# Norms moved behind the products in a four-layer cross-attention kernel

## The diff under test

- Layer 1: the MLP's first products take the transposed sums, times `postnorm_w` alone. The inverse root is spread over the partitions by a product with the identity (`bc`), copied to SBUF, and multiplied on VectorE to each product before the gelu. `x + out_b` is summed ahead on GpSimd.
- Roots: `vareps` on VectorE, a square root on ScalarE, a reciprocal on VectorE. Three `table` steps in front of them and three behind them run a small activation of the function that comes next.
- Layers 2 and 3: gamma is multiplied ahead of the root, and beta with the position codes is added in one pass. The query product takes these unnormalised features without a turn; its weights are made `gq * W - column mean`, `W.T @ bq` is its bias, and the root is multiplied on behind it. Transposes serve for the statistics alone. The normalised residual (`ql`) is computed during the attention.
- End of layer 3: the output product comes out with features on the partitions; the FFN's first products take the sums, and the root of their layer norm is multiplied on behind them. The second product is split into three parts and a fourth (`f5a`, `f5`).
- All five orders of work are new.

```diff
 # TensorE
             elif kind == "1.yt":
-                q.wait_ge("dve.f2", "1.f2")
+                q.wait_ge("dve.f1", "1.f1", 1)
...
+            elif kind == "1.bc":
+                q.wait_ge("dve.rstd", "1.rstd")
+                b, = q.banks_read(st)
+                for tt in range(2):
+                    x = e.matmul(PS[:, b, tt * 128:tt * 128 + 128], sm1[:, 2 + tt:3 + tt].broadcast_to([128, 128]), ident[:, :], start=True, stop=True,
+                                 skip_group_check=True)
+                x.then_inc(q.sem("pe.bc", st), 1)
...
+            if kind == "3.qp":
+                return ([(l3.wq[:, c, n * 128:n * 128 + 128], l2.X[:, c, :]) for c in range(2)], bqw[:, n:n + 1], 512,
+                        16, (l3.Q, ), slice(8 * n, 8 * n + 8), slice(0, 512), 0)
...
             elif kind == "3.f4":
-                q.wait_ge("w3f", "3.wf")
-                q.wait_ge("act.f3", "3.f3", 2)
-                b, = q.banks_read(st)
-                products(q, PS[:, b, :], [(t.w1[:, c, n * 128:n * 128 + 128], t.HT[:, c, :]) for c in range(2)]).then_inc(q.sem("pe.lin", st), 1)
+                q.wait_ge("dve.wc", "3.wc", 1)
+                q.wait_ge("dve.f1", "3.f1", 1)
+                b, = q.banks_read(st)
+                products(q, PS[:, b, :], [(t.w1[:, c, n * 128:n * 128 + 128], t.RT[:, c, :]) for c in range(2)]).then_inc(q.sem("pe.lin", st), 1)
 # ScalarE
+            elif what in ("root", "qroot"):
+                w = 4 if y == "3" else 2
+                q.wait_ge("dve.eps", kind[:-4] + "eps")
+                e.activation(root[:, 0:w], vareps[:, 0:w], ACT.Sqrt).then_inc(q.sem("act.root", st), 1)
+            elif what == "table":
+                q.wait_ge("pool.start", "0.start")
+                e.activation(hot[:, :], ident[:, 0:1], (ACT.Gelu_apprx_tanh, ACT.Exp, ACT.Gelu)[int(y) - 1] if n else ACT.Sqrt)
...
             elif kind == "1.fc1":
-                q.wait_ge("pe.lin", *st)
+                q.wait_ge("dve.scaled", *st)
                 for k in range(2):
                     o = 2 * n + k
-                    x = e.activation(t.H1[:, o, :], PS[:, COUNTS.bank[st][0], 256 * k:256 * k + 256], ACT.Gelu_apprx_tanh, bias=col["mb1"][:, o:o + 1])
+                    x = e.activation(t.H1[:, o, :], t.H1[:, o, :], ACT.Gelu_apprx_tanh, bias=col["mb1"][:, o:o + 1])
 # VectorE
             elif kind == "1.f1":
-                q.wait_ge("rows", "0.rowsload")
+                q.wait_ge("pool.lato", "1.lato", n)
                 q.wait_ge("pe.lin", *st)
-                q.next_needs(e.tensor_tensor(t.Y[:, n, :], PS[:, bank, :], LAT[:, n, :], ALU.add))
-                e.tensor_tensor(t.Y[:, n, :], t.Y[:, n, :], ob1[:, :], ALU.add).then_inc(q.sem("dve.f1", st), 1)
...
+                e.tensor_tensor(t.Y[:, n, :], PS[:, bank, :], t.LATO[:, n, :], ALU.add).then_inc(q.sem("dve.f1", st), 1)
...
+            elif kind == "1.fc1":
+                q.wait_ge("pe.lin", *st)
+                q.wait_ge("act.bc", "1.bc")
+                e.tensor_tensor(t.H1[:, 2 * n:2 * n + 2, :], PS[:, bank, :].rearrange("p (a b) -> p a b", a=2),
+                                t.RB[:, None, :].broadcast_to([128, 2, 256]), ALU.mult).then_inc(q.sem("dve.scaled", st), 1)
...
             elif kind == "2.f3":
                 x = t.X[:, n, :]
                 q.wait_ge("dve.rstd", "2.rstd")
-                q.wait_ge("rows2", "2.rowsload")
-                q.next_needs(e.tensor_scalar(x, x, mv[:, n, 0:1], rs[:, n:n + 1], ALU.subtract, ALU.mult))
-                q.next_needs(e.tensor_tensor(x, x, t.g[:, :], ALU.mult))
-                e.tensor_tensor(x, x, t.be[:, :], ALU.add).then_inc(q.sem("dve.f3", st), 1)
+                q.wait_ge("dve.f2", "2.f2", n)
+                q.wait_ge("pool.pb", "3.pb")
+                e.scalar_tensor_tensor(out=x, in0=x, scalar=rs[:, n:n + 1], in1=l3.PB[:, n, :], op0=ALU.mult, op1=ALU.add
+                                       ).then_inc(q.sem("dve.f3", st), 1)
...
+                if kind == "3.qp":
+                    q.wait_ge("act.bc", "3.bc", 0)
+                    q.wait_ge("dve.wb", "3.wb", 0)
+                    q.wait_ge("pe.proj", *st)
+                    e.tensor_tensor(F[i][:, 0:w], PS[:, bank, 0:w], t.RB[0][:, :], ALU.mult).then_inc(q.sem("dve.scaled", st), 1)
...
+            elif kind == "3.f4":
+                q.wait_ge("pe.lin", *st)
+                q.wait_ge("act.bc", "3.bc", 2)
+                e.tensor_tensor(t.G[:, n, :], PS[:, bank, :], t.RB[2][:, :], ALU.mult).then_inc(q.sem("dve.scaled", st), 1)
```

More of the change, by code:

```diff
@@ L24 @@
[L24 to L28, removed]
@@ new lines @@
+        3.norm 1 0, 3.sc 2 13-14, 3.vals 2 1, 3.sc 2 15, 3.sc 3 0, 3.vals 2 2, 3.sc 3 1-2, 3.vals 2 3, 3.sc 3 3,
+        3.wb 1 0, 3.sc 3 4, 3.turned 2 0, 3.sc 3 5, 3.vals 3 0, 3.sc 3 6-7, 3.norm 2 0, 3.sc 3 8-9, 3.vals 3 1,
+        3.sc 3 10-15, 3.vals 3 2-3, 3.turned 3 0, 3.norm 3 0, 3.put 3 0, 3.f1 0 0, 3.f1 1 0, 3.f3 0 0, 3.f3 1 0,
+        3.f4 0 0, 3.f4 1 0, 3.bc 2 0, 3.f4 2 0, 3.f4 3 0, 3.f5a 0 0, 3.f5 0 0, 3.f5a 1 0, 3.f5 1 0""",
+    "act": """
+        0.start 0 0, 0.proj 0 0-1, 0.proj 1 0, 0.x 0 0, 0.proj 1 1, 0.turn 0 0, 1.kctx 0 0, 0.sc 0 0-9, 0.turn 1 0,
+        0.sc 0 10-11, 0.x 0 1, 0.sc 0 12-15, 0.sc 1 0-2, 0.out 0 0, 0.sc 1 3-4, 1.kctx 1 0, 0.sc 1 5-7, 0.turn 2 0,
+        0.sc 1 8-15, 0.sc 2 0-4, 0.out 1 0, 0.sc 2 5-6, 1.kctx 2 0, 0.sc 2 7-11, 0.turn 3 0, 0.sc 2 12-15, 0.f3 0 0,
+        0.sc 3 0-1, 0.sq 0 0, 0.sc 3 2, 0.out 2 0, 0.sc 3 3, 1.kctx 3 0, 0.sc 3 4-15, 0.out 3 0, 1.lat 0 0, 0.put 3 0,
+        0.f3 1 0, 0.sq 1 0, 1.lat 1 0, 1.klat 0 0, 1.q 0 0, 1.q 1 0, 1.klat 1 0, 1.klat 2 0, 1.turn 0 0, 1.q 2 0,
+        1.klat 3 0, 1.sc 0 0-2, 1.q 3 0, 1.turn 1 0, 1.sc 0 3-7, 1.sc 1 0-3, 1.turn 2 0, 1.sc 1 4, 1.out 0 0,
+        1.sc 1 5-7, 1.sc 2 0-3, 1.turn 3 0, 1.out 1 0, 1.sc 2 4-7, 1.sc 3 0-2, 1.out 2 0, 1.sc 3 3-7, 1.table 0 0,
+        1.out 3 0, 1.f1b 0 0, 1.f1b 1 0, 1.root 0 0, 1.table 1 0, 1.yt 0 0, 1.bc 0 0, 1.fc1 0 0, 3.ktr 0 0, 1.fc1 1 0,
+        3.ktr 1 0, 1.fc1 2 0, 1.fc1 3 0, 2.k 0 0, 1.fc1 4 0, 1.fc1 5 0, 3.proj 0 1, 1.fc1 6 0, 1.fc1 7 0, 3.proj 1 1,
+        2.xt 0 0, 2.xt 1 0, 2.q 0 0, 2.q 1 0, 2.q 2 0, 2.turn 0 0, 2.q 3 0, 3.wc 0 0, 2.sc 0 0-4, 2.turn 1 0,
+        2.sc 0 5-7, 2.sc 1 0, 2.out 0 0, 2.sc 1 1-4, 2.turn 2 0, 2.sc 1 5-7, 2.sc 2 0, 2.out 1 0, 2.sc 2 1-4,
+        2.turn 3 0, 2.sc 2 5-7, 2.sc 3 0, 2.out 2 0, 2.sc 3 1-7, 2.table 0 0, 2.out 3 0, 2.put 3 0, 2.root 0 0,
+        3.qroot 0 0, 2.table 1 0, 3.bc 0 0, 3.qp 0 0, 3.qp 1 0, 3.turn 0 0, 3.sc 0 0-9, 3.turn 1 0, 3.sc 0 10-15,
+        3.sc 1 0-3, 3.bc 1 0, 3.sc 1 4, 3.out 0 0, 3.sc 1 5-11, 3.turn 2 0, 3.sc 1 12-15, 3.sc 2 0-7, 3.out 1 0,
+        3.sc 2 8-10, 3.turn 3 0, 3.sc 2 11-14, 3.wc 1 0, 3.sc 2 15, 3.sc 3 0-2, 3.out 2 0, 3.sc 3 3-15, 3.table 0 0,
+        3.out 3 0, 3.ql 0 0, 3.ql 1 0, 3.put 3 0, 3.root 0 0, 3.table 1 0, 3.bc 2 0, 3.f4 0 0, 3.f4 1 0, 3.f4 2 0,
+        3.f4 3 0""",
@@ new lines @@
+    "sp": """
+        0.start 0 0, 0.load 0 0, 0.ones 0 0, 0.proj 0 0-1, 0.mask 0 0, 0.proj 1 0, 0.turn 0 0, 0.proj 1 1, 0.turn 1 0,
+        0.turn 2 0, 1.onesk 0 0, 0.move 0 0, 1.kctx 0 0, 0.move 1 0, 0.turn 3 0, 1.kctx 1 0, 0.move 2 0, 1.kctx 2 0,
+        1.kctx 3 0, 1.onesq 0 0, 1.mask 0 0, 1.w1 0 0, 1.klat 0 0, 1.q 0 0, 1.klat 1 0, 1.q 1 0, 1.turn 0 0, 1.q 2 0,
+        1.klat 2 0, 1.klat 3 0, 1.turn 1 0, 1.q 3 0, 1.turn 2 0, 1.w2a 0 0, 1.turn 3 0, 2.w 0 0, 3.w 0 0, 2.mask 0 0,
+        1.w2b 0 0, 3.proj 0 1, 2.onesq 0 0, 2.k 0 0, 3.wf 0 0, 2.onesk 0 0, 3.proj 1 1, 2.q 0 0, 3.onesq 0 0, 2.q 1 0,
+        2.turn 0 0, 2.q 2 0, 2.turn 1 0, 2.q 3 0, 2.turn 2 0, 2.move 0 0, 2.rowsload 0 0, 2.turn 3 0, 3.onesk 0 0,
+        2.move 1 0, 3.post 0 0, 2.move 2 0, 3.qp 0 0, 3.turn 0 0, 3.qp 1 0, 3.turn 1 0, 3.turn 2 0, 3.move 0 0,
+        3.turn 3 0, 3.move 1 0, 3.move 2 0, 3.f5 0 0, 3.f5 1 0""",
@@ L153 @@
     RAISES |= {y + ".turned": ["pe.turned", "dve.rec"], y + ".norm": ["pe.norm", "dve.norm"]}
-PROJ = ("0.proj", "1.kctx", "1.klat", "1.q", "2.k", "2.q", "3.proj")
+ROOTS = {"1.eps": "1.rstd", "2.eps": "2.rstd", "3.qeps": "3.qrstd", "3.eps": "3.rstd"}
+for y, z in ROOTS.items():
+    RAISES |= {y: ["dve.eps"], z[:-4] + "root": ["act.root"], z: ["dve.rstd"]}
+PROJ = ("0.proj", "1.kctx", "1.klat", "1.q", "2.k", "2.q", "3.proj", "3.qp")
 for y in PROJ:
     RAISES[y] = ["pe.proj", "act.part0", "dve.rest", "dve.part1", "dve.part2"]
+RAISES["3.qp"] = ["pe.proj", "dve.scaled", "act.part0", "dve.rest", "dve.part1", "dve.part2"]
 MOVES = {
@@ L332, in build_program @@
         ident, identb, ones = small("ident", [128, 128]), small("identb", [128, 128], bf16), small("ones", [128, 32])
-        magic = small("magic", [128, 3, 8])
+        magic, hot = small("magic", [128, 3, 8]), small("hot", [128, 1])
+        bqw, b1w, mr = small("bqw", [128, 2]), small("b1w", [128, 4]), small("mr", [128, 4])
+        vareps, root = small("vareps", [128, 4]), small("root", [128, 4])
```

(167 more changed lines are left out.)

287 lines of the change are left out of this document (139 added, 148 removed), and 9 rows, old and new, of tables (FILLS, MOVES).

## The program it belongs to

```
L0: x = instance_norm(x) * std + mean          # attention statistics, 16 heads, 512 keys
L1: a = attention(x, concat(c, x)) @ out_w + out_b + x
    y = a * rsqrt(mean(a*a, -1) + 1e-6) * postnorm_w
    x = gelu_tanh(y @ mlp_w1 + b1) @ mlp_w2 + b2 + x      # 512 -> 2048 -> 512
L2: a = attention(x, c) @ Wo + bo + x
    x = (a - mu) * rsqrt(var + 1e-6) * gamma + beta
L3: q  = layer_norm((x + pos).T, gq, bq)       # 512 tokens, 256 features
    kv = layer_norm((c + pos).T, gkv, bkv)
    r = attention(q @ Wq, kv @ Wk, kv @ Wv) @ Wo + q
    h = gelu(layer_norm(r, gf, bf) @ W1 + b1) @ W2 + b2   # 256 -> 512 -> 256
    out = (h + r).T
```

## The kernel as it stood

| what | value |
|---|---|
| median of 3 runs | 494.3 us (493.9 to 497.27) |
| the profiled execution, its span | 493.84 us, 492.0 us |
| PE busy (share of the span) | 406.8 us (83%) |
| DVE busy | 269.6 us (55%) |
| ACT busy | 170.8 us (35%) |
| the chain that ended last, by engine | PE 66%, DVE 16%, DMA 6%, ACT 5% |
| PE busy, granted clock from 366 to 390 us | 11.56 us, 0.57 |
| PE busy, granted clock from 455 to 482 us | 20.14 us, 0.81 |
| an inverse root on VectorE in the chain, e.g. | 359.09 to 361.44 us |

### One profiled run, no edit

One profiled execution on the slowest core, in us unless ns is written; L12 is line 12 of the kernel. 1 busy time (PEld: TensorE's weight loads), 2 busy tenths in 40 slices (PEclk: granted clock), 3 DMA queues, 4 the chain that ended last, 5 costly groups with the idle time before them and its releaser, 6 DMA issues.

```text
span 492.0 us, 5797 instructions; the slowest of 8 cores (485.1 to 492.0 us)
## 1 busy us (share of the span) xinstructions
PE 406.8 (83%) x2130; PEld 192.5 (39%) x2130; DVE 269.6 (55%) x561; ACT 170.8 (35%) x309; POOL 69.5 (14%) x90
## 2 busy tenths in 40 slices
PE   3397999978899999799999777888824679998687
PEld 1143332322366664487744642333312112332442
DVE  0578698735359872606002689766273788740511
ACT  1103366764312564232011123237101017777131
POOL 1305000002032455000013600000000100021000
PEclk9869899989999999999999967689975659999959
DMA  6786101216043519890013621000000210010001
GB/s 165 164 240 151 33 22 35 56 34 215 8 118 97 176 48 337 258 276 1 0 55 94 202 66 33 2 12 18 12 0 1 85 44 2 1 34 23 0 1 43
DMA packets 32272, 38.89 MB, mean 79 GB/s; under 512 B 4252, under 2 KB 22932, under 8 KB 32116
## 3 DMA queue, kind: packets, MB, share of 16 engines
q1 hardware_dynamic: 28164, 27.44, 19.3%
q0 software_dynamic: 3264, 10.29, 7.5%
q10 hardware_dynamic: 816, 0.79, 0.5%
HBM read 22.84 MB, written 0.52 MB: 47 GB/s over the span
## 4 chain that ended last, share of the span: by engine, by line
PE 66%; DVE 16%; DMA 6%; ACT 5%; issue 3%; SPq 2%; POOL 1%; DVEq 0%; ACTq 0%
PE PS L413 20%; PE PS L603 9%; PE PS L687 6%; PE PS L568 5%; PE PS L541 4%; PE PS L619 3%; DVE M L965 3%; PE PS L418 3%; PE PS L660 2%; ACT P L812 2%; DMA w_v_w<-in_v_w 2%; PE PS L573 2%; PE PS L633 2%; DVE JK L959 2%; PE PS L582 1%
## 5 line engine op out<-in xcount | busy, mean ns | idle before, releaser
L812 ACT ACTIVATE P<-PS 128x512 f32<-128x512 f32 x168 | 93.8, 596 | 57.0 <-PE PS L568 38.4
L965 DVE TENSOR_REDUCE M<-PS 128x2 f32<-128x1024 f32 x80 | 95.0, 1217 | 18.7 <-PE PS L541 14.2
L541 PE MATMUL PS<-K,Q 97*128 97x512 bf16 (+1 forms) x128 | 45.2, 454 | 16.5 <-DMA K<-T 7.9
L603 PE MATMUL PS<-P,V 128*32 128x512 f32 (+1 forms) x448 | 55.3, 580 | 1.3 <-ACT P L812 1.2
L568 PE MATMUL PS<-Q,K 100*128 100x512 bf16 (+1 forms) x128 | 44.3, 393 | 5.0 <-DMA Q<-MT 2.5
L1003 DVE RECIPROCAL SS<-PS 128x512 f32<-128x512 f32 (+1 forms) x8 | 20.5, 2556 | 17.6 <-PE PS L619 17.6
L568 PEld LDWEIGHTS PS<-Q,K 100*128 100x128 bf16 (+1 forms) x128 | 11.2, 98 | 48.2 <-ACT P L812 35.4
L959 DVE CUSTOM_DVE_ANT_0 JK<-PS,MK 128x256 f32<-128x256 f32 x64 | 27.1, 423 | 3.8 <-PE PS L551 1.9
L413 PE MATMUL PS<-YT,w_mlp_w 128*128 128x256 f32 x128 | 28.1, 380 | 1.2 <-ACT YT L854 1.2
L778 ACT ACTIVATE T<-PS,cols 128x256 bf16<-128x256 f32 (+1 forms) x21 | 10.8, 513 | 52.0 <-PE PS L413 51.6
L541 PEld LDWEIGHTS PS<-K,Q 97*128 97x128 bf16 (+1 forms) x128 | 11.5, 106 | 43.4 <-DVE M L965 16.8
(11 more groups left out here) (203 smaller groups left out, 604.5 us busy)
## 6 DMA issues: line engine op xcount, KB each, us to landing
w_mlp_w<-in_mlp_w SPq DMA_DIRECT2D x4, 1024.0 KB, 9.9
Q<-T SPq DMA_DIRECT2D x16, 128.0 KB, 3.1
K<-T SPq DMA_DIRECT2D x16, 128.0 KB, 3.2
w_mlp_w2a<-in_mlp_w SPq DMA_DIRECT2D x1, 2048.0 KB, 9.3
w_mlp_w2b<-in_mlp_w SPq DMA_DIRECT2D x1, 2048.0 KB, 12.8
KA<-T SPq DMA_DIRECT2D x24, 64.0 KB, 2.0
kept_rows<-in_rows POOLq DMA_DIRECT2D x1, 1216.0 KB, 10.8
Q<-T POOLq DMA_DIRECT2D x8, 128.0 KB, 2.6
```

The lines of the kernel that those rows point to most:

```text
L541: x = e.matmul(PS[:, b, :], t.Q[0:rows_, hd, qt * 128:qt * 128 + 128], t.K[0:rows_, hd, :], start=True, stop=True)
L603: x = e.matmul(PS[32 * m:32 * m + 32, 6, 0:w], lhs, rhs, start=(j == 0), stop=(j == (1 if y == "2" else 3)), tile_position=(0, 32 * m), sk ...
L812: e.activation(to, x, ACT.Exp, scale=t.scale).then_inc(q.sem("act.exp", st), 1)
L965: x = e.tensor_reduce(m[:, qt, 2 * h:2 * h + 2], PS[:, b0:b1 + 1, :], AX.X, ALU.max)
```

## Forecast, written ahead of the run

The prediction took TensorE to bound nearly all of the chain, waiting for norms around the change. Gains of 4.5, 12 and 6.5 us, together 23 us, gave 471 us, range 461 to 481.

## On the chip

Change in run time: -4.5%.

The changed kernel is faster: the ratio of its time to that of the kernel before is 0.9546, with a 95% interval of 0.9485 to 0.9606; the runs compared took 472.0, 472.8 and 473.2 us against 494 before. In other runs of most kernels here some cores are granted 0.81 of TensorE's clock for long stretches, and those runs take some 485 us or more; they stay out of the comparisons, and of an experiment with such cores only the other cores' lengths are used.

A forecast was written before the change was run, and what follows sets the result against it.

The forecast's parts named there:

- nearly all of the chain was TensorE's: Whole kernel: the chain that ends last is nearly all TensorE, which waits for norms around the change.
- The second layer's MLP: Second layer's sums to first MLP product: two of four passes and the root leave the path, about 4.5 us gained.
- The step that took the whole root off this path: Second layer, ahead of the MLP: the whole root leaves the path; products start at about 205.3 instead of 209.84.
- From the third layer to the last softmax: Third layer's first pass to last layer's scores: roots, passes, normalisation, transposes and query products go, 12 us gained.
- it took the query products (3.80 us before) off the path: Last layer's start: 3.80 us of query products run beside the statistics; four statistics and two small roots remain.
- The end: Last output product to the end: half of the FFN's first product runs during the statistics, 6.5 us gained.
- the 2 us for scaling and gelu: End of the kernel, FFN: scaling and gelu add about 2 us, within the 6.5 us gain.
- The softmax behind keeps its length: Last attention, behind the query's parts: the softmax was to take as long as before.
- The orders elsewhere: Outside the three paths: new orders, with table switches and TensorE's clock, move the time some microseconds either way.
- The feared stop of VectorE ahead of the fourth MLP product: VectorE waits for last layer's weights, TensorE stops 12 us, new orders cost 16: 499 us; chance slower 0.03.

## Looking back

### Why the prediction came out in sum, and where it missed

**The main cause: the three norm chains between layers on which TensorE waited are shorter, by 4.3, 12.0 and 8.8 us, some 25 us together, while all else nearly cancels and the total is 24.0 us (means of the 8 cores).** The time fell from 494 us to between 472 and 473 us, ratio 0.9546. That the new orders of work were the cause instead is excluded for the head: with the old orders there, the kernel still took 475.0 us and kept all three short gaps.

The forecast opened with a reading that was wrong, that nearly all of the chain was TensorE's: it was 66% before. No term of its sum rests on that.

**The second layer's MLP: forecast 4.5 us, measured 4.3.** The size was right, the reason only in part. With the norm ahead of the MLP again (and the PSUM banks kept), the gap is 6.0 us on most cores, against 5.0 now and 9.2 before. So putting the root behind the products is worth 1.0 us of it; the same roots taken on VectorE cost 1.5 us. The rest is read from the two chains and was not put back: a pass saved in each half, and the copy of the turned sums, which ScalarE and VectorE now share (0.74 us in the chain instead of 1.58). The step that took the whole root off this path, but for ScalarE's squares and its square root, failed: ScalarE's table switch stood there too, 1.28 us in the chain ahead of the copy of the turned sums, and the sum had no term for it. The Trainium skill (ScalarE: Activation LUTs, "What ACT_TABLE_LOAD costs") has about 1,283 ns for that load; the trace agrees, 1.28 us. It adds a drain of some 1,380 ns; here ScalarE's next instruction starts 0.01 us behind the load, and the measurement decides.

On the slowest core this gap is 8.1 us: TensorE stood before the key product of the third layer until that layer's weights had landed (7.26 us behind their issue), with the MLP products queued behind it. Two cores had waited so before the change (gaps of 11.1 and 12.9 us). That, and a start of 29.0 us on this core where the mean is 25.9, is most of why the slowest core's time fell by 20.6 us and the mean of the cores by 24.0.

**From the third layer to the last softmax: forecast 12 us, measured 12.0.** This is the largest term. The two roots of this stretch cost 3.5 us when put back on VectorE, and query products that wait for the statistics 2.9 us. The other 5 to 6 us are the passes, the last statistics, the normalisation and the turn back that are no longer in the chain; they were read from the two chains and not put back one by one. One step of the forecast came out the other way round: it took the query products (3.80 us before) off the path and left the last statistics and their root on it. In the changed kernel the turns (1.97 us) and the query products (3.22 us) are on the path, and the statistics' root is ready 0.9 us before they end. That the sum was still 12 is in part luck. The granted clock was 0.50 in both kernels while these products ran or began (362 to 382 us before, 346 to 352 now, core 1), so little was gained there.

**The end: forecast 6.5 us, measured 8.8.** Two terms were mis-sized. The FFN's first products were taken at a mixture of clocks. Before, VectorE worked on passes, statistics and the root from 460.9 to 468.7, and from 463.4 on TensorE had nothing in that time but a turn of 1.09 us. Its granted clock was then 0.50 from 468.7 to 477.5, and the products took 10.19 us. Now the same products take 6.88 us at 1.00, the first half beside the statistics as forecast. And the 2 us for scaling and gelu did not come: the second product, split into parts, follows the first without a gap (452.88 on core 1). With the products put behind the root again, one core kept full clock and ended in 26.3 us, others had part of the stretch at a granted clock of 0.50, 1.2 of 2.4 GHz, and took up to 29.0. The Trainium skill (TensorE: Matmul & The Clock Gate, "What's actually happening") says that "the default state is throttled, and activity releases the throttle"; the end before, at 0.50 behind 5.3 us with 1.09 us of products, agrees.

**The softmax behind keeps its length: this step failed.** The last attention grew from 71.0 to 76.9 us. TensorE sets its length (busy for 69.0 of 76.6 us on core 1), and the change moved work into it for which the forecast had no term: folding gamma and column means into the FFN's weights, beta's product, the broadcast of the mean. Left out, together with their copies and passes on ScalarE and VectorE, they return 2.8 us (76.6 to 73.8 on core 1 and core 0). The rest, 3 us, stays open: with the old order of this attention on top it was still 73.3, with the PSUM banks kept as they were 73.8 to 74.8. The old order is back at its old length behind the last row maxima (23.8 us against 23.9 before), but takes 49.5 us up to them against 46.9, and no run shows why.

**The orders elsewhere: forecast as some microseconds either way.** The head gained 5.4 us; with the old orders it has its old 175.5 again. The miss in the last attention and this gain, with 2.3 us more at the end, nearly cancel; that 471 came so close is luck in this part. The feared stop of VectorE ahead of the fourth MLP product did not come: 62.1 us from the first MLP product to the queries, as before, with the weights' loads late or early.

### What to carry to other kernels

A norm between two matrix stages is worth shortening by what TensorE truly waits for: count the passes, turns and products that can run beside the statistics, and add the clock that a gap costs the products behind it. Work taken out of such a gap has to go somewhere; put into a stage that TensorE bounds, it comes back as length (here 2.8 us for 3.5 us of TensorE's busy time). When a step that fills a bank is added or removed, look at who waits for whom in every later stage that shares the ring, before putting a difference down to the step.

### What was not expected of the hardware and the schedule

- One PSUM filling fewer in the second layer lengthened the third layer's attention from 67 to 73 us to 76 to 80 through waits for banks, and a filling whose result nobody reads took it back to 66.9 to 69.8.
- Products with one column are not free. Beta's product, 16 instructions of 128x1, kept TensorE busy for 1.84 us on core 1 of the changed kernel:

```profile
422.97 1.84 PE L431 MATMUL PS<-cols,w_W 128*128 128x1 f32 x16
```

That is 0.115 us each, against 0.22 for products of 256 columns in the MLP (before the change, 96 of them in 20.99 us), both at a granted clock of 1.00. Weight loads fill the time of the one-column products: PEld is busy for 1.90 of the 2.00 us from 422.9 on.
